# A decoder layer's constants in five groups with their splits as units of the orders, and the last layer norm in groups of 2, 4, 4, 4 and 2 token tiles

**Profile.** How to read it: one execution, slowest core, us unless ns; L and a number is a source line. 1 busy time by engine, 2 the same in 40 slices (tenths; PEclk the granted TensorE clock), 3 DMA queues, 4 the chain that set the end, 5 groups by cost and what they waited for, 6 DMA issues and landing times.

```text
span 770.8 us, 22764 instructions
## 1 busy us (share of the span) xinstructions
PE 630.1 (82%) x8056; PEld 453.7 (59%) x8057; DVE 519.7 (67%) x1113; ACT 380.2 (49%) x791; POOL 320.6 (42%) x276
## 2 busy tenths in 40 slices
PE   0678789889989999888986677569999999999940
PEld 0446566566656667665653345357777777777730
DVE  4668887787865876757486668726666666666635
ACT  2326667657547576575767441034444344444412
POOL 2696574543423553421001029424454444444422
PEclk9967999999989999999999678779999999999985
DMA  7154624131320313214224122102222322322226
GB/s 237 58 148 124 206 63 119 40 104 26 98 70 14 112 42 73 69 26 114 71 97 137 56 82 74 64 28 43 41 41 44 52 41 41 48 47 41 43 32 213
DMA packets 39799, 59.34 MB, mean 77 GB/s; under 512 B 6736, under 2 KB 27472, under 8 KB 39600
## 3 DMA queue, kind: packets, MB, share of 16 engines
q1 hardware_dynamic: 32240, 48.12, 21.1%
q0 software_dynamic: 7488, 10.23, 8.3%
HBM read 34.08 MB, written 11.67 MB: 59 GB/s over the span
## 4 chain that ended last, share of the span: by engine, by line
PE 44%; DVE 11%; ACT 4%; DMA 3%; issue 3%; POOL 1%; ACTq 0%; DVEq 0%; POOLq 0%
PE bank L1562 7%; PE bank L1184 4%; PE bank L1564 4%; DVE mxc L946 3%; PE bank L1210 3%; PE bank L1552 3%; ACT probs L702 2%; PE max_scores L1552 2%; PE bank L1554 2%; DMA x_sb<-x_rows,slot_row 2%; PE max_scores L1554 2%; PE max_scores L1553 2%; PE bank L1553 2%; PE exp_scores L1538 2%; PE exp_scores L1249 2%
## 5 line engine op out<-in xcount | busy, mean ns | idle before, releaser
L702 ACT ACTIVATE probs<-exp_scores 128x768 f32<-128x768 f32 (+1 forms) x128 | 117.5, 918 | 111.7 <-PE exp_scores L1241 50.4
L606 POOL DMA_INDIRECT acc_rows<-x_res,slot_row x39 | 65.3, 1674 | 122.1 <-DVE x_res L1102 119.1
L1562 PE MATMUL bank<-w_sb,wp 128*128 x312 | 110.0, 380 | 2.0 <-DVE wp L1089 2.0
L946 DVE TENSOR_REDUCE mxc<-max_scores 128x4 f32<-128x1024 f32 x64 | 78.1, 1221 | 31.6 <-PE max_scores L1255 31.3
L1564 PE MATMUL bank<-w_sb,wp 128*128 x312 | 85.1, 273 | 0.0
L911 DVE TENSOR_REDUCE mx<-max_scores 128x6 f32<-128x768 f32 x64 | 60.9, 952 | 25.6 <-PE max_scores L1223 25.6
L1087 DVE CAST wp<-probs 128x512 f16<-128x512 f32 x78 | 33.6, 431 | 64.5 <-ACT probs L765 64.5
L765 ACT ACTIVATE probs<-bank,b_sb 128x128 f32<-128x128 f32 x152 | 43.5, 370 | 65.2 <-PE bank L1554 65.2
L765 ACT ACTIVATE probs<-max_scores,b_sb 128x128 f32<-128x128 f32 x160 | 45.6, 369 | 59.6 <-PE max_scores L1554 59.6
L1184 PE MATMUL bank<-probs,w_sb 128*32 128x256 f32 x768 | 58.6, 410 | 6.8 <-ACT probs L702 6.0
L1552 PE MATMUL max_scores<-xT,w_sb 128*128 128x128 f16 x320 | 60.5, 222 | 1.2 <-DVE xT L1081 1.2
(11 more groups left out here) (230 smaller groups left out, 1752.6 us busy)
## 6 DMA issues: line engine op xcount, KB each, us to landing
w_sb<-w_sb SPq DMA_DIRECT2D x192, 64.0 KB, 2.1
wstage<-in_w_exp SPq DMA_DIRECT2D x16, 512.0 KB, 4.0
w_sb<-in_w_exp SPq DMA_DIRECT2D x8, 512.0 KB, 4.0
wp<-in_w_exp SPq DMA_DIRECT2D x8, 512.0 KB, 4.2
x_sb<-in_x_by_feature SPq DMA_DIRECT2D x8, 256.0 KB, 3.5
ctx_raw<-in_ctx SPq DMA_DIRECT2D x8, 256.0 KB, 3.8
x_res<-in_x SPq DMA_DIRECT2D x8, 256.0 KB, 3.6
x_rows<-x SPq DMA_DIRECT2D x8, 256.0 KB, 2.4
```

Source lines behind the costliest of these rows:

```text
L606: nc.gpsimd.indirect_dma_start(out=acc_rows[:, :], out_offset=bass.IndirectOffsetOnAxis(ap=slot_row[:, n:n + 1], axis=0), in_=yb[n % 2], i ...
L702: nc.scalar.activation(probs[:, 2 * (k % 2):2 * (k % 2) + 2, 0:cols], ps_e[:, :, 0:cols], ACT.Exp, scale=(SELF_SCALE, CROSS_SCALE)[a]).the ...
L946: nc.vector.tensor_reduce(mxc[:, 2 * k:2 * k + 2, :], ps_m[:, :, :].rearrange("p h (a k) -> p h a k", a=2), axis=AX.X, op=ALU.max).then_in ...
L1562: mm(o[:, 0:2 * D], ah[:, u, f, :], weights(e, at, 2 * D), start=(f == 0), stop=(f == FC - 1), skip_group_check=True)
```

**Starting point.**

| what | before |
|---|---|
| time, median of 3 | 777.57 us |
| profiled execution, its own time | 772.65 us |
| its span | 770.8 us |
| busy: TensorE, VectorE, ScalarE, GpSimd | 630.1, 519.7, 380.2, 320.6 us |
| 0 to 20 us: TensorE busy; DMA | 0.22 us; 229 GB/s |
| 20 to 50 us: TensorE, VectorE, GpSimd busy | 20.52, 20.64, 23.08 us |
| 90 to 170 us: TensorE, VectorE, ScalarE busy | 70.80, 63.31, 52.35 us |
| 470 to 741 us (experts): TensorE busy | 250.38 us |
| 741 to 771 us: TensorE, VectorE, ScalarE busy | 1.62, 12.43, 4.36 us |
| TensorE waiting in 20 to 440 us, largest | for the cross maxima of VectorE: 11.1 us in 20 waits, the longest 1.3 us |
| an expert weight piece | 512 KB |

**Task.**

```python
kv_c = x @ W_kv
kv_c = kv_c * jax.lax.rsqrt(jnp.mean(kv_c * kv_c, axis=-1, keepdims=True) + EPS) * g_kv
q_c = x @ W_q
...
scores = jnp.where(causal[None, None], scores, jnp.float32(-jnp.inf))
attn = jax.nn.softmax(scores, axis=-1)
...
x = _layernorm(x + attn_out)
x = _layernorm(x + cross_attn(x, ctx, ctx, W, b))
x = _layernorm(x + experts(x))
```

**Change tried.** The sixteen loads of constants, which were waited for all together, become five groups, issued between the first loads of x and of expert weights: latents' weights; rope weights; content and value weights; tables; and masks with the rest. The split of each weight group, and the copies of the masks, become units (`ph`, `pl`, `mk`) in the orders of ScalarE and VectorE, and each unit of TensorE waits for its own group. The raw weights lie in two other stretches of SBUF. Cross attention's transposed maxima move from PSUM bank 1 to 0, its last two products from bank 1 to 3, and the moves of the rope and the content part have a semaphore each. All five orders are written anew, over the whole of attention. The last layer norm loads and stores groups of 2, 4, 4, 4 and 2 token tiles, and ScalarE scales all tiles but the last.

```diff
 SCALAR_ORDER = """
-xt.0 wh0.0 wh1.0 sq.0 qc.0 xt.1 wh2.0 ca0.0 va.0 sq.1 ca1.0 ct0.0 xt.2 qc.1 ct1.0 ca2.0 wh3.0 ca3.0 ca0.1 ct0.1 ct1.1
...
+wh0.0 ph0.0 xt.0 ph1.0 sq.0 wh1.0 qc.0 wh2.0 ph2.0 xt.1 ca0.0 va.0 cx.0 ct0.0 sq.1 qc.1 xt.2 ct1.0 ca1.0 ca2.0 ca3.0
...
 VECTOR_ORDER = """
-wl0.0 wl1.0 kv.0 la.0 kt.0 ro0.0 ro1.0 ro2.0 ro3.0 wl2.0 kv.1 ct0.0 ct1.0 la.1 kt.1 ro0.1 ro1.1 sm0.0 ro2.1 sm1.0
...
+wl0.0 pl0.0 pl1.0 kv.0 la.0 wl1.0 kt.0 ro0.0 wl2.0 ro1.0 ro2.0 pl2.0 ro3.0 kv.1 ct0.0 ct1.0 la.1 mk.0 kt.1 ro0.1 sm0.0
+ro1.1 sm1.0 ro2.1 sm2.0 ro3.1 sm3.0 sm4.0 kv.2 sm5.0 ct0.1 sm6.0 ct1.1 la.2 sm7.0 sn.0 sc.0 ro0.2 wl3.0 wl0.1 ro1.2
...
 SYNC_ORDER = """
-x.0 w0.0 w1.0 c.0 w2.0 x.1 x.2 mc0.0 mc1.0 mc2.0 mv0.0 w3.0 mv1.0 x.3 mc3.0 mv2.0 mc4.0 mv3.0 mc5.0 mc6.0 w0.1 mv4.0
...
+w0.0 rl0.0 rl1.0 x.0 w1.0 rl2.0 rl3.0 x.1 w2.0 rl4.0 c.0 x.2 mv0.0 mv1.0 mc0.0 mc1.0 mc2.0 mc3.0 mv2.0 mc4.0 mc5.0
...
+LAST = [(0, 2), (2, 6), (6, 10), (10, 14), (14, 16)]
...
-        W_RAW = [(W_KV, W_KR), (W_KR, W_KC), (W_KC, W_ALL)]
-        wraw = tail[:, 4096:4096 + W_ALL]
+        W_RAW = [[(W_KV, W_QR, P)], [(W_QR, W_QC, P)], [(W_QC, W_KC, P), (W_KC, W_ALL, KVR)]]
+        raw_xc, raw_cont = tail[:, 11264:11264 + W_QC], tail[:, 8192:8192 + W_ALL - W_QC]
...
-        ps_max = [ps_x[i] for i in (2, 1)]
+        ps_max = [ps_x[i] for i in (2, 0)]
         ps_o = [[ps_x[i] for i in (0, 2)], [ps_x[i] for i in (1, 0)]]
         ps_tok = [[ps_x[i] for i in (2, 0)], [ps_x[i] for i in (2, 1)]]
-        ps_back = [ps_x[i] for i in (0, 1)]
-        ps_out = [ps_x[i] for i in (0, 1)]
+        ps_back = [ps_x[i] for i in (0, 3)]
+        ps_out = [ps_x[i] for i in (0, 3)]
...
-        c_ld, r_ld = sem("consts_loaded"), sem("raw_weights_loaded")
+        r_ld = [sem(f"raw_weights_loaded{i}") for i in range(3)]
+        t_ld, c_ld, z_st = sem("tables_loaded"), sem("consts_loaded"), sem("zero_rows_stored")
...
-        raw_loads = [
-            (raw(W_KV, DC * KVR).rearrange("p (c n) -> p c n", c=DC), w_kv.rearrange("(c p) n -> p c n", p=P)),
-            (raw(W_Q, DC * QR).rearrange("p (c n) -> p c n", c=DC), w_q.rearrange("(c p) n -> p c n", p=P)),
-            (raw(W_QR, H * RD), wq_rope[:, :]), (raw(W_QC, H * HD), wq_content[:, :]),
-            (raw(W_KR, DC * H * RD).rearrange("p (c n) -> p c n", c=DC), wk_rope.rearrange("(c p) n -> p c n", p=P)),
-            (raw(W_KC, H * HD, KVR), wk_content[:, :]),
-            (raw(W_V, D, KVR), wv[:, :])]
-        loads = [(tab[:, :], table[:, :]),
-                 (wo_sb[:, :, :], wo.rearrange("(c p) n -> p c n", p=P)),
-                 (wx_sb[:, :, :], wx.rearrange("(c p) n -> p c n", p=P)),
-                 (wg_sb[:, :, :], wg.rearrange("(c p) n -> p c n", p=P)),
-                 (g_sb[:, :], g_kv.rearrange("(r a) -> r a", a=1)),
-                 (xb_sb[:, :], xb.partition_broadcast(P)), (bg_sb[:, :], bg.partition_broadcast(P)),
-                 (b1_sb[:, :], b1t[:, :]), (raw_masks, masks[:, :])]
-        N_LOADS, N_RAW = len(loads), len(raw_loads)
+            return raw_xc[0:rows, at:at + n] if at < W_QC else raw_cont[0:rows, at - W_QC:at - W_QC + n]
+
+        const_loads = [
+            [(raw(W_KV, DC * KVR).rearrange("p (c n) -> p c n", c=DC), w_kv.rearrange("(c p) n -> p c n", p=P)),
+             (raw(W_Q, DC * QR).rearrange("p (c n) -> p c n", c=DC), w_q.rearrange("(c p) n -> p c n", p=P))],
+            [(raw(W_QR, H * RD), wq_rope[:, :]),
+             (raw(W_KR, DC * H * RD).rearrange("p (c n) -> p c n", c=DC), wk_rope.rearrange("(c p) n -> p c n", p=P))],
+            [(raw(W_QC, H * HD), wq_content[:, :]),
+             (raw(W_KC, H * HD, KVR), wk_content[:, :]),
+             (raw(W_V, D, KVR), wv[:, :])],
+            [(g_sb[:, :], g_kv.rearrange("(r a) -> r a", a=1)),
+             (tab[:, :], table[:, :])],
+            [(raw_masks, masks[:, :]),
+             (wo_sb[:, :, :], wo.rearrange("(c p) n -> p c n", p=P)),
+             (xb_sb[:, :], xb.partition_broadcast(P)),
+             (wx_sb[:, :, :], wx.rearrange("(c p) n -> p c n", p=P)),
+             (wg_sb[:, :, :], wg.rearrange("(c p) n -> p c n", p=P)),
+             (bg_sb[:, :], bg.partition_broadcast(P)),
+             (b1_sb[:, :], b1t[:, :])]]
...
-            sp.dma_start(x_sb[:, :, :], x_cols[:, :, 0:T]).then_inc(x_ld, 16)
-            sp.dma_start(loads[0][0], loads[0][1]).then_inc(c_ld, 16)
-            for dst, src in raw_loads:
-                sp.dma_start(dst, src).then_inc(r_ld, 16)
-            for dst, src in loads[1:]:
-                sp.dma_start(dst, src).then_inc(c_ld, 16)
-            sp.wait_ge(c_ms, 1)
-            sp.dma_start(x2_rows[TOK:ROWS, :], oP[0][:, 0, :]).then_inc(x2_st, 16)
-            sp.dma_start(acc_rows[TOK:ROWS, :], oP[0][:, 0, :]).then_inc(x2_st, 16)
-            sp.wait_ge(x2_st, 32)
-
             for u, k, b in order(SYNC_ORDER):
                 rows = slice(b * TT, b * TT + TT)
-                if u == "load_x" and b:
-                    sp.wait_ge(a_xT, b)
-                    sp.wait_ge(p_xT, b)
+                if u == "load_x":
+                    if b:
+                        sp.wait_ge(a_xT, b)
+                        sp.wait_ge(p_xT, b)
                     sp.dma_start(x_sb[:, :, :], x_cols[:, :, b * T:(b + 1) * T]).then_inc(x_ld, 16)
+                elif u == "load_constants":
+                    for dst, src in const_loads[k]:
+                        sp.dma_start(dst, src).then_inc((r_ld + [t_ld, c_ld])[k], 16)
+                    if k == 4:
+                        sp.wait_ge(c_ms, 1)
+                        sp.dma_start(x2_rows[TOK:ROWS, :], oP[0][:, 0, :]).then_inc(z_st, 16)
+                        sp.dma_start(acc_rows[TOK:ROWS, :], oP[0][:, 0, :]).then_inc(z_st, 16)
...
-            for k in range(4):
-                sp.dma_start(fin[:, 4 * k:4 * k + 4, :], acc_st_rows[:, 4 * k:4 * k + 4, :]).then_inc(f_ld[k], 16)
-            for k in range(4):
-                sp.wait_ge(v_f, k + 1)
+            for k, (t0, t1) in enumerate(LAST):
+                sp.dma_start(fin[:, t0:t1, :], acc_st_rows[:, t0:t1, :]).then_inc(f_ld[k], 16)
+            for k, (t0, t1) in enumerate(LAST):
                 sp.wait_ge(a_f, k + 1)
-                sp.dma_start(out_rows[:, 4 * k:4 * k + 4, :], fin[:, 4 * k:4 * k + 4, :]).then_inc(f_st, 16)
-            sp.wait_ge(f_st, 64)
+                if k == len(LAST) - 1:
+                    sp.wait_ge(v_f, 1)
+                sp.dma_start(out_rows[:, t0:t1, :], fin[:, t0:t1, :]).then_inc(f_st, 16)
+            sp.wait_ge(f_st, 16 * len(LAST))
...
-            act_e.wait_ge(r_ld, 16 * N_RAW)
-            for at, end in W_RAW:
-                rows = KVR if at == W_KC else P
-                nc.scalar.activation(wph[0:rows, at:end], wraw[0:rows, at:end], ACT.Copy, scale=W_SCALE).then_inc(pw_hi, 1)
-            act_e.wait_ge(c_ld, 16 * N_LOADS)
             act_e.wait_ge(c_ms, 1)
-            act_e.wait_ge(pw_lo, 3)
-            act_e.wait_ge(x2_st, 32)
...
+                if u == "projections_high":
+                    act_e.wait_ge(r_ld[k], 16 * len(const_loads[k]))
+                    for at, end, rows in W_RAW[k]:
+                        last = nc.scalar.activation(wph[0:rows, at:end], raw(at, end - at, rows), ACT.Copy, scale=W_SCALE)
+                    last.then_inc(pw_hi, 1)
...
             tile(N_TILES - 1, 0, 2 * (N_TILES - 2), False)
-            for k in range(4):
+            for k, (t0, t1) in enumerate(LAST):
                 act_e.wait_ge(v_nb, k + 1)
-                for t in range(4 * k + 2, 4 * k + 4):
+                for t in range(t0, t1 - (k == len(LAST) - 1)):
...
-            dve.wait_ge(c_ld, 16 * N_LOADS)
-            nc.vector.tensor_copy(ident_b[:, :], ident)
-            nc.vector.tensor_copy(ident_h[:, :], ident)
-            nc.vector.tensor_copy(mask_b[:, :], raw_masks[:, M_QUERY:M_QUERY + P])
-            nc.vector.tensor_copy(maskt_b[:, :], raw_masks[:, M_KEY:M_KEY + P])
-            nc.vector.tensor_copy(half_b[:, :, :].rearrange("p a m -> p (a m)"), raw_masks[:, M_HALF:M_HALF + 2 * P])
-            nc.vector.tensor_copy(up_b[:, :], raw_masks[:, M_UP:M_UP + P]).then_inc(c_bf, 1)
-            for n, (at, end) in enumerate(W_RAW):
-                dve.wait_ge(pw_hi, n + 1)
-                rows = KVR if at == W_KC else P
-                nc.vector.scalar_tensor_tensor(wpl[0:rows, at:end], wraw[0:rows, at:end], W_SCALE, wph[0:rows, at:end],
-                                               ALU.mult, ALU.subtract).then_inc(pw_lo, 1)
-            dve.wait_ge(pw_lo, 3)
...
+                if u == "projections_low":
+                    dve.wait_ge(pw_hi, k + 1)
+                    for at, end, rows in W_RAW[k]:
+                        last = nc.vector.scalar_tensor_tensor(wpl[0:rows, at:end], raw(at, end - at, rows), W_SCALE,
+                                                              wph[0:rows, at:end], ALU.mult, ALU.subtract)
+                    last.then_inc(pw_lo, 1)
```

(143 more changed lines are left out.)

124 lines of the change are left out of this document (32 added, 92 removed), and 1 row of the table UNITS.

**Predicted.** The prediction took the start to be bound by loading and splitting all constants and the final layer norm by VectorE, with attention unchanged: 777.6 - 6 - 2.5 = 769 us, between 762 and 775.

**Outcome.** New time over old: 0.9736, so faster.

The changed kernel takes 756.56 us (median of 4 runs, 754.11 to 758.85) against 777.5 us before (median of 4 runs, one more than the 777.57 us above), a ratio of 0.9736 (95% interval 0.9685 to 0.9788): 20.9 us faster, where 8.5 were forecast, and below the range. The two profiled executions lie nearer to each other than the medians: 772.65 us before, under its median, and 758.85 us after, which is the longest of its four runs, with spans of 770.8 and 756.9 us. The differences of the two traces therefore add up to 13.9 us; the sizes of the parts are taken from the experiments.

The account below looks back on a forecast made before the run.

Parts of the forecast that it names:

- 6 us from the earlier start: Kernel start: the first matmul comes some 8 us earlier, 2 us are lost before the first softmax exponential, 6 us arrive there.
- 2.5 us from the last layer norm: Closing layer norm: fewer VectorE scalings, ScalarE ending earlier, and two-tile first load and last store together save 2.5 us.
- I take no change: Some 400 us of attention: new orders and PSUM banks, waits mostly near 1 us; no change, several us either way.
- the first matmul near 12 us: Kernel start: x lands near 9.5 us behind 1.77 MB, split to matmul takes 2.1 us; some 8 us earlier than 19.78.
- 2 us for the splits and masks: Before the first exponential: second and third groups' splits and the masks stand in the chain's engines and cost 2 us.
- ScalarE finish 1.2 us earlier: Last layer norm: ScalarE ends near 764.5 us in place of 765.7, as seven scalings of 0.36 us leave VectorE.
- The way to the other side: Attention: new orders cost each of eight batches 1.5 us, 12 us against 8.5 gained, giving 781 us; slower had chance 0.08.

**Why the forecast was wrong: the attention stretch, taken as unchanged, holds the largest part of the gain.**

The forecast had three terms: 6 us from the earlier start, 2.5 us from the last layer norm, and nothing from the 400 us of attention between them, for 769 us. Measured were 756.56 us, and 753.58 in a second timing.

**The step that failed: "I take no change" for the new orders and banks.** It was argued from single waits, mostly near 1 us. Their sum was not weighed, though the largest group in the table of before adds up to 11.1 us, and no reason was given why new orders would leave them as they are. With the orders and banks of before put back alone the kernel took 769.85 us, 13.3 us more than in the first timing; with the orders and banks changed alone it took 764.46 us against 775.14 for the kernel before beside it, 10.7 us less. That is the main cause of the outcome. It shows from the first to the last softmax exponential on ScalarE, which marks the attention stretch: 393.0 us before, 396.0 with the orders and banks undone, and 385.9 and 382.8 in the two profiled executions of the changed kernel.

The windows view of that stretch, from the end of its first exponential to the end of its last, shows what became shorter. The columns are: start and end, length in us, busy us (with counts) of TensorE, its weight loads, VectorE, ScalarE and GpSimd, then TensorE's granted clock, DMA share and GB/s. The rows are the kernel before; the orders and banks undone; cross attention's output put back into bank 1; and the two executions of the changed kernel:

```profile
65.30:458.50 393.20, 337.84 (x5063) 231.07 (x5061) 285.59 (x543) 245.88 (x379) 141.70 (x122) 0.96 0.29 83
63.10:459.30 396.20, 337.29 (x5063) 230.54 (x5061) 286.67 (x543) 245.81 (x380) 139.53 (x122) 0.97 0.28 82
60.70:452.70 392.00, 337.68 (x5062) 233.60 (x5060) 278.05 (x550) 245.78 (x380) 142.71 (x125) 0.96 0.29 83
63.60:449.70 386.10, 333.98 (x5062) 233.34 (x5060) 277.80 (x550) 246.24 (x379) 142.15 (x125) 0.97 0.29 83
60.70:443.70 383.00, 331.70 (x5062) 231.19 (x5060) 277.79 (x550) 245.99 (x379) 141.95 (x125) 0.98 0.30 84
```

TensorE is idle for 55.4 and 58.9 us with the old orders and for 52.1 and 51.3 in the changed kernel. It is also busy for 3.3 to 6.1 us less, with the same matmuls, which goes with the slightly higher granted clock.

**Within it, the new bank for cross attention's output is worth 8.0 us with the new orders.** With that output (its transposes back and its projection) in bank 1 again, and all orders new, the kernel took 764.56 us, 8.0 us more than in the first timing. TensorE then waits 5.1 us in four places at that bank, once 2.57 us for VectorE to read a rope product that lies there. In bank 3 none of those waits appears. They are not the whole account: against the two executions of the changed kernel TensorE is idle for 2.2 and 3.0 us more in all, and busy for 3.7 and 6.0 us more. This is a statement about the new orders. In the kernel before, which shares bank 1 in the same way, waits with those names add up to 0.4 us at most in this stretch, so the move makes room for the new orders and does not repair a cost of the old ones. The old orders with the new banks were not tried.

**The rest, 5.3 us (769.85 to 764.56), came with the orders and the move of the transposed maxima to bank 0.** Here TensorE's busy time stays (337.29 and 337.68 us), and its idle time falls from 58.9 to 54.3. What fell are its waits for VectorE's work on the maxima: those for self attention's maxima (`mx`), the negated ones (`negm`) and the transposed ones (`mT`) add up to 10.9 us with the orders and banks undone, 2.3 with the output in bank 1, and 2.3 in the changed kernel. The waits for cross attention's maxima, the largest group before the change, stay (11.1 us, and 10.8 in the changed kernel). The largest of those that fell, with the orders and banks undone:

```profile
PE max_scores L1228 <- DVE mx L925: 4.5, 7, 0.9
...
PE bank L1183 <- DVE negm L966: 3.1, 2, 2.3
```

and in the changed kernel:

```profile
PE max_scores L1230 <- DVE mx L927: 0.5, 2, 0.3
PE bank L1185 <- DVE negm L968: 0.5, 1, 0.5
```

VectorE itself has become shorter: in that stretch it is busy 286.67 us with the orders and banks undone and 277.80 in the changed kernel. The groups of its instructions (busy us, mean ns of one) show where, first with the orders and banks undone:

```profile
L931 DVE SCALAR_TENSOR_TENSOR w_sb<-wstage,w_sb 128x1024 f16<-128x1024 f32 x12 | 17.6, 1466 | 0.8 <-ACT w_sb L737 0.8
...
L837 DVE TENSOR_SCALAR x<-x,mv,rstd 128x256 f32<-128x256 f32 x30 | 15.5, 558 | 2.6 <-POOL rstd L533 2.6
...
L931 DVE SCALAR_TENSOR_TENSOR w_sb<-w_sb 128x1024 f16<-128x1024 f32 x6 | 9.0, 1503 | 0.9 <-ACT w_sb L737 0.9
```

and in the changed kernel:

```profile
L933 DVE SCALAR_TENSOR_TENSOR w_sb<-wstage,w_sb 128x1024 f16<-128x1024 f32 x12 | 14.6, 1219 | 0.4 <-ACT w_sb L739 0.4
L839 DVE TENSOR_SCALAR x<-x,mv,rstd 128x256 f32<-128x256 f32 x30 | 11.7, 433 | 2.4 <-POOL rstd L535 2.4
...
L933 DVE SCALAR_TENSOR_TENSOR w_sb<-w_sb 128x1024 f16<-128x1024 f32 x6 | 7.3, 1224 | 1.5 <-ACT w_sb L739 1.5
```

The same 48 instructions take 42.1 and 33.6 us, 8.5 us less. The long ones meet a GpSimd instruction, as in the timeline of the kernel before:

```profile
102.18 2.27 POOL L562 TENSOR_TENSOR w_sb<-w_sb,swaps 128x512 f32<-128x512 f32 x1
103.23 2.30 DVE L917 SCALAR_TENSOR_TENSOR w_sb<-wstage,w_sb 128x1024 f16<-128x1024 f32 x1
104.41 2.14 POOL L565 TENSOR_TENSOR w_sb<-w_sb 128x512 f16<-128x512 f32 x1
```

An expert-weight split that takes 1.22 us in the median takes 2.30 between two instructions of GpSimd, of which the second is long itself: `L565` takes 2.14 us here and 1,222 ns in the mean of all 32. In the kernel before, all 15 long ones of these two kinds (8 splits over 1.3 us, 7 scalings of a layer norm over 0.48) overlap a GpSimd instruction in the trace, and in the changed kernel 4 are long. Not every meeting costs time: in the changed kernel 10 of the 30 other splits overlap one too. The Trainium skill, "SBUF — State Buffer", section "SBUF: two separate sides", says that VectorE and GpSimd share one pair of ports under an exclusive lock, which concerns a VectorE instruction with two SBUF inputs, as the split has, when the GpSimd instruction reads SBUF. The trace is in line with it, with 2.30 us against 1.22. How much of the 5.3 us is due to these meetings, and how much to other waits, no run has isolated; it is argued from the trace alone. With the output in bank 1 VectorE is at 278.05 us too and the kernel is still 8.0 us slower, so the shorter VectorE time does not account for the bank's share.

**The start: right up to the first matmul, and mis-sized behind it.** The forecast put the first matmul near 12 us, behind 1.77 MB of loads (which include x itself); it came at 12.30, and at 11.24 in the second profiled execution. It counted 2 us for the splits and masks that now stand between the first matmul and the first exponential, and let 6 us arrive there. From the one to the other are 44.7 us before and 50.4 and 48.7 after, 4.0 to 5.7 us more, so that the first exponential comes at 62.7 and 59.9 us against 64.5, and 1.8 to 4.6 us arrive. With the old orders the new start moves it to 62.3 us, and the start and the end together gain 4.6 us. Undoing the start alone cost 3.9 us against the first timing and 6.9 against the second, but in that run the first exponential comes at 67.7 us, later than before the change.

**The end: mis-sized, about 1 us for 2.5.** The forecast let ScalarE finish 1.2 us earlier. VectorE did get free, but the work went to ScalarE, which becomes the limit: it scales 13 tiles one behind the other in 6.75 us and ends 16.3 us after the loads are issued, against 16.2 before. What is gained is behind it: from ScalarE's end to the end of the span are 4.1 us with a last store of two tiles (752.82 to 756.9) and 5.1 with four (765.68 to 770.8). From the issue of the loads to the end are 20.4 us, 21.3 before, and 21.5 with the old end alone put back.

**The way to the other side did not come:** new orders that cost each batch 1.5 us. The opposite happened: 10.7 us for eight batches, or 1.3 us each, were gained.

**What to carry to other kernels.**

A kernel whose engines run fixed orders has two costs that the shares of busy time do not point to: a unit that waits at a PSUM bank for a reader of an unrelated product, and a VectorE instruction that is long where GpSimd runs beside it. Read both before saying that a reordering is neutral: list the waits that name another product in the same bank, add up the waits for each engine, and compare the longest with the median of one VectorE instruction. A start that is made earlier counts at the first unit of the long stretch behind it, and not at the first matmul: here 7.5 us at the one were 1.8 to 4.6 at the other.
